# Weight tiles of the second feed-forward layer split inside the first layer's attention, and three tensors carried across the two blocks

## The diff under test

Twelve tiles are loaded, split and stored in even runs 4 to 14 of the first layer, two a run, one at a time through `x_res` (the load) and `o_hl` (the split parts). Identity, first pass's rows and a four-slot buffer for expert weight pieces live in `Shared`, outside both layers. The first layer loads the first four pieces and the first rows near its end, and its wait for the stored sums moves to the second layer's first load of sums. The passes lose the tile work.

```diff
+                        if 4 <= u < 4 + TILES1:            # program of layer0, q == 0
+                            if k in (2, 12):
+                                st.load_tile(u - 4 + k // 12)
+                            if k in (6, 18):
+                                st.split_tile(u - 4 + k // 18)
+                            if k in (11, 23):
+                                st.put_away(u - 4 + k // 23)
...
+                            if k == 17:                     # u == UNITS + 1
+                                st.fetch_expert()
...
+                def fetch_expert(self):                     # SP
+                    sp.wait_ge(pv_step, UNITS * STEPS)
+                    for g in range(SLOTS_RAW):
+                        src, dst = raw_piece(g, e_w1, e_w2, slice(0, 1), shared.pieces)
+                        sp.dma_start(dst, src).then_inc(shared.piece_in[g], 16)
...
+                def load_tile(self, j):                     # SP
+                    released(sp, self.w_r)
+                    sp.dma_start(stage, w_tiles[j]).then_inc(staged, 16)
+
+                def put_away(self, j):
+                    sp.wait_ge(gu_lo, j + 1)
+                    sp.dma_start(gu_scratch[j], raw(set_gu).rearrange("p i k n -> p (i k n)")).then_inc(scratched, 16)
+                    sp.wait_ge(down_lo, j + 1)
+                    sp.dma_start(down_scratch[j], raw(set_down).rearrange("p i n -> p (i n)")).then_inc(scratched, 16)
...
-            sp.wait_ge(sum_stored, ROWS_OUT * B)            # end of layer0's SP program
+            sp.wait_ge(applied, B * NT)
+            sp.dma_start(x_res[:], x_sorted.rearrange("(n t p) d -> n p t d", t=NT, p=P)[ORDER_OF_PASSES[0]])\
+              .then_inc(shared.rows_in, 16)
+            sp.wait_ge(scratched, 32 * TILES1)
...
+                def split_tile(self, j):                    # POOL
+                    src = stage[:, 0:KD * GU].rearrange("p (k n) -> p k n", k=KD)
+                    pool.wait_ge(gu_hi, j + 1)
+                    pool.tensor_tensor(set_gu[:, 1], src, raw(set_gu[:, 0]), ALU.subtract).then_inc(gu_lo, 1)
...
+                def split_tile(self, j):                    # DVE
+                    dve.wait_ge(down_hi, j + 1)
+                    dve.scalar_tensor_tensor(set_down[:, 1], stage[:, KD * GU:RAW_TILE], 0.5, raw(set_down[:, 0]),
+                                             ALU.mult, ALU.subtract).then_inc(down_lo, 1)
...
+                def split_tile(self, j):                    # ACT
+                    act.wait_ge(staged, 16 * (j + 1))
+                    after(act, scratched, 32 * j)
+                    act.activation(set_gu[:, 0], stage[:, 0:KD * GU].rearrange("p (k n) -> p k n", k=KD), ACT.Copy)\
+                       .then_inc(gu_hi, 1)
+                    act.activation(set_down[:, 0], stage[:, KD * GU:RAW_TILE], ACT.Copy, scale=0.5).then_inc(down_hi, 1)
...
             st.e_load(0)                                    # passes of layer1
-            for c in range(SLOTS_RAW - 1):
-                st.e_fetch(c)
             st.e_residual(0)
...
-            if 1 <= i <= 3 and g % 4 == 2:                  # before_runs
-                st.prepare(4 * (i - 1) + g // 4)
+            if i == 1 and g == 6:
+                st.split_router()
...
                 def e_load(self, i):                        # SP
                     if i > 0:
                         filled(sp, self.w_e)
-                    sp.dma_start(e_x[:], e_x_view[ORDER_OF_PASSES[i]]).then_inc(e_x_in, 16)
+                        sp.dma_start(e_x[:], e_x_view[ORDER_OF_PASSES[i]]).then_inc(e_x_in, 16)
...
                 def e_residual(self, i):
+                    if i == 0:
+                        sp.wait_ge(shared.sum_stored, NT * 16 * B)
```

More of the change, by code:

```diff
@@ L104, with layer0 @@
 GROUP_ORDER = [("up", 0)] + [g for j in range(1, COMMON) for g in (("up", j), ("down", j - 1))] + [("down", COMMON - 1)]
-def layer0(nc, x_in, wqkv, bqk, bv_row, bo, causal_in, w1, w2, b1, b2, gate, e_w2, e_b1, e_b2,
-           before_in, place_in, steps_in, ident_in, x_sorted, sum_sorted, places_out, plan_out, e_bias_out):
+def layer0(nc, shared, x_in, wqkv, bqk, bv_row, bo, causal_in, w1, w2, b1, b2, gate, e_w2, e_b1, e_b2,
+           before_in, place_in, steps_in, ident_in, e_w1, x_sorted, sum_sorted, places_out, plan_out, e_bias_out,
+           w_tiles, gu_scratch, down_scratch):
     x_view = x_in.rearrange("(n t p) d -> n p t d", t=NT, p=P)
@@ L121, in layer0 @@
         b2_sb = sb("b2", [P, KD])
-        ident = sb("ident", [P, P])
+        ident = shared.ident
         causal = sb("causal", [P, S])
         x_sb = sb("x", [P, NT, D])
-        x_res = sb("x_res", [P, NT, D])
+        x_res = shared.rows
         xt = sb("xt", [P, 2, KD, S], F32R)
@@ L133, in layer0 @@
         mrow = sb("mrow", [64, P], F32R)
-        probs = [sb(f"probs{i}", [P, 4, PROB_ROW[i]]) for i in range(PARTS)]
+        probs = [shared.pieces] + [sb(f"probs{i}", [P, 4, PROB_ROW[i]]) for i in range(1, PARTS)]
         pv_sb = [sb(f"pv_sb{i}", [P, S]) for i in range(2)]
@@ L170, in layer0 @@
         gate_raw = x_res[:, 0:EXPERTS]
+        stage = x_res[:].rearrange("p t d -> p (t d)")[:, 0:RAW_TILE]
+        o_flat = o_hl[:].rearrange("p i k s -> p (i k s)")
+        set_gu = o_flat[:, 0:2 * KD * GU].rearrange("p (i k n) -> p i k n", i=2, k=KD)
+        set_down = o_flat[:, 2 * KD * GU:2 * KD * GU + 2 * D].rearrange("p (i n) -> p i n", i=2)
         ps = ph.psum("ps", [P, 8, S])
@@ L176, in layer0 @@
         set_up = sem("set_up")
-        ident_in_sem = sem("ident_in")
+        ident_in_sem = shared.ident_in
         w_in = sem("w_in")
@@ L221, in layer0 @@
         y_free = sem("y_free")
-        sum_stored = sem("sum_stored")
+        sum_stored = shared.sum_stored
+        staged = sem("staged")
+        gu_hi = sem("gu_hi")
+        gu_lo = sem("gu_lo")
+        down_hi = sem("down_hi")
+        down_lo = sem("down_lo")
+        scratched = sem("scratched")
         def after(eng, semaphore, value):
@@ L385, in layer0, with load_tile, split_tile, put_away @@
         class Stages:
+            def load_tile(self, j): pass
+            def split_tile(self, j): pass
+            def put_away(self, j): pass
+            def fetch_expert(self): pass
             def load_x(self, n): pass
@@ L819, in maxima @@
                     act.activation(mrow[:, :], ps[0:64, w[1], 0:P], ACT.Copy).then_inc(free[w[1]], 1)
+                def split_tile(self, j):
[4 more added lines that the diff above has]
+                    act.activation(set_down[:, 0], stage[:, KD * GU:RAW_TILE], ACT.Copy, scale=0.5).then_inc(down_hi, 1)
                 def transpose_out(self, n, k, w):
                     filled(act, w)
+                    after(act, scratched, 32 * min(2 * n, TILES1))
                     act.activation(o_hl[:, 0, k], ps[:, w[1]], ACT.Copy).then_inc(o_hi, 1)
@@ L1085, with raw_piece, __init__, layer1 @@
 RAW_TILE = KD * GU + D
-def layer1(nc, x1_sorted, sum_sorted, plan, e_w1, e_w2, e_b1, e_bias, x_sorted, places_in, x_in, weights, rope_q_in, rope_k_in, band_in, w_tiles, w_router, bias, lower, spread, ident_in,
+def raw_piece(g, w1, w2, expert, slots):
+    what, c = PIECES[g % NP]
+    dst = slots[:, g % SLOTS_RAW].rearrange("p (k n) -> p k n", k=2)
+    if what == "w1":
+        cols = slice(c * HID_COMMON // 4, (c + 1) * HID_COMMON // 4)
+        return w1[expert, :, cols].rearrange("e (k p) n -> p (e k) n", p=P), dst
+    rows = slice(2 * c * P, (2 * c + 2) * P)
+    return w2[expert, rows].rearrange("e (j p) n -> p (e j) n", p=P), dst
+class Shared:
+    def __init__(self, nc, ctx):
+        ph = Phase(nc, ctx, "s")
+        self.ident = ph.sb("ident", [P, P])
+        self.ident_in = ph.sem("ident_in")
+        self.rows = ph.sb("rows", [P, NT, D])
+        self.rows_in = ph.sem("rows_in")
+        self.pieces = ph.sb("pieces", [P, SLOTS_RAW, 2 * D])
+        self.piece_in = [ph.sem(f"piece_in{i}") for i in range(SLOTS_RAW)]
+        self.sum_stored = ph.sem("sum_stored")
+def layer1(nc, shared, x1_sorted, sum_sorted, plan, e_w1, e_w2, e_b1, e_bias, x_sorted, places_in, x_in, weights, rope_q_in, rope_k_in, band_in, w_router, bias, lower, spread,
            gu_scratch, down_scratch, x_out):
@@ L1120, in layer1 @@
         o_hl = sb("o_hl", [P, 2, KD, S], F32R)
-        x3 = [sb(f"x3{i}", [P, NT, D]) for i in range(2)]
+        x3 = [sb("x30", [P, NT, D]), shared.rows]
         GU_RES, DOWN_RES = T_SHARED * 2 * KD * GU, T_SHARED * 2 * D
@@ L1157, in layer1 @@
         masked = sb("masked", [P, 2, NT, E])
-        beats = sb("beats", [P, 2, NT, E, E])
+        beats = shared.pieces[:].rearrange("p s n -> p (s n)").rearrange("p (a t e f) -> p a t e f", a=2, t=NT, e=E)
         rank = sb("rank", [P, NT, E])
@@ L1177, in layer1 @@
         spread_raw = x3[0][:].rearrange("p t d -> p (t d)").rearrange("p (j c) -> p j c", c=P)
[L1178 to L1183, removed]
+        e_raw = shared.pieces
         e_x = x3[1]
```

(59 more changed lines are left out.)

## The computation

```python
# x: (8, 512, 256), all float32
x = layernorm(x + attention0(x))   # 16 heads of 16, causal, softmax over 512
x = layernorm(x + ffn0(x))         # shared 256-1024-256 with relu, plus one of 2 experts of the same size
x = layernorm(x + attention1(x))   # 16 query heads, 4 key heads, rotary, window of +-32
x = layernorm(x + ffn1(x))         # below

def ffn1(x):                       # shared silu(gate) * up, hidden 512, and 16 experts of hidden 64
    shared = silu(x @ sg.T) * (x @ su.T) @ sd.T
    top 4 experts of the best 2 of 4 groups, weights w from the sigmoid scores, normalised
    h = silu(einsum('sc,ech->esh', x, gate_w)) * einsum('sc,ech->esh', x, up_w)
    return shared + einsum('esh,ehc->sc', h * w.T[:, :, None], down_w)
```

## The kernel as it stood

| | before |
|---|---|
| median time | 2053.81 us |
| profiled execution | 2055.03 us, its span 2053.3 us |
| PE busy | 1811.3 us (88%) |
| DVE busy | 1166.2 us (57%) |
| POOL busy | 846.2 us (41%) |
| ACT busy | 814.6 us (40%) |
| DMA | 187.94 MB, mean 92 GB/s |

### One profiled run, no edit

How to read it: one execution, slowest core, us unless ns; L and a number is a source line. 1 busy time by engine, 2 the same in 40 slices (tenths; PEclk the granted TensorE clock), 3 DMA queues, 4 the chain that set the end, 5 groups by cost and what they waited for, 6 DMA issues and landing times.

```text
span 2053.3 us, 27912 instructions
## 1 busy us (share of the span) xinstructions
PE 1811.3 (88%) x9472; PEld 1228.6 (60%) x9472; DVE 1166.2 (57%) x3554; ACT 814.6 (40%) x1564; POOL 846.2 (41%) x873
## 2 busy tenths in 40 slices
PE   4899999999999996678888978999899999999987
PEld 3465556555555555556665656666566666666666
DVE  4636556564645513256555656576666667575765
ACT  2424444444544443456434523333333333333322
POOL 1103343333335343346535444544545454544432
PEclk7658999999998998789889989999999999999998
DMA  7505332341423001567534242424242333322223
GB/s 160 108 19 78 58 63 43 63 73 43 68 52 58 23 21 44 184 228 244 167 99 112 73 150 74 111 68 121 73 117 82 97 100 88 91 71 91 82 67 98
DMA packets 122177, 187.94 MB, mean 92 GB/s; under 512 B 16692, under 2 KB 75316, under 8 KB 122036
## 3 DMA queue, kind: packets, MB, share of 16 engines
q1 hardware_dynamic: 117428, 173.56, 33.5%
q0 software_dynamic: 4608, 12.59, 1.7%
HBM read 112.16 MB, written 32.00 MB: 70 GB/s over the span
## 4 chain that ended last, share of the span: by engine, by line
PE 31%; DVE 11%; POOL 6%; ACT 4%; issue 4%; DMA 2%; SPq 1%; ACTq 0%; POOLq 0%; DVEq 0%
PE l_ps L64 16%; PE l_ps L2467 3%; PE l_ps L2637 3%; PE l_ps L2512 2%; POOL l_x L1898 2%; PE l_ps L2526 2%; DVE l_hidden L2210 1%; POOL l_rot L1831 1%; DVE l_ps L1996 1%; PE l_ps L2501 1%; POOL l_h_hl L1904 1%; PE l_ps L2621 1%; DMA l_beats<-in_f_w_dram 1%; DVE l_hidden L2191 1%; DVE l_h_hl L1933 1%
## 5 line engine op out<-in xcount | busy, mean ns | idle before, releaser
L64 PE MATMUL l_ps<-l_fxt,l_f_w 128*128 128x512 f32 x1584 | 445.7, 420 | 8.7 <-DVE l_f_w L1924 4.6
L64 PEld LDWEIGHTS l_ps<-l_fxt,l_f_w 128*128 128x128 f32 x1584 | 304.2, 199 | 88.5 <-issue 16.4
L698 DVE CUSTOM_DVE_ANT_0 l_ps<-l_ps,l_causal 128x128 f32<-128x128 f32 (+3 forms) x512 | 240.1, 514 | 139.2 <-PE l_ps L911 135.9
L808 ACT ACTIVATE l_probs<-l_ps 128x384 f32<-128x384 f32 (+1 forms) x384 | 195.4, 525 | 164.4 <-PE l_ps L924 131.5
L1904 POOL TENSOR_TENSOR l_h_hl<-l_hidden,l_h_hl 128x512 fp32r<-128x512 f32 x96 | 131.7, 1372 | 268.5 <-ACT l_h_hl L2377 268.5
L1996 DVE CUSTOM_DVE_ANT_0 l_ps<-l_ps,l_band 128x192 f32<-128x192 f32 (+1 forms) x512 | 164.2, 363 | 128.2 <-PE l_ps L2512 127.3
L580 POOL TENSOR_SCALAR_AFFINE_SELECT l_probs<-l_probs 128x512 f32<-128x512 f32 (+1 forms) x96 | 79.8, 835 | 307.6 <-ACT l_probs L808 307.5
L911 PE MATMUL l_ps<-l_k_st,l_q_st 48*128 48x128 f32 (+3 forms) x512 | 173.1, 419 | 19.8 <-issue 11.6
L924 PE MATMUL l_ps<-l_q_st,l_k_st 50*128 50x128 f32 (+3 forms) x512 | 176.1, 409 | 8.1 <-DVE l_rowmax L698 3.1
L2309 ACT ACTIVATE l_probs<-l_ps 128x320 f32<-128x320 f32 (+1 forms) x256 | 117.2, 458 | 133.4 <-PE l_ps L2501 69.1
L2637 PE MATMUL l_ps<-l_h_hl,l_f_w 128*128 128x512 f32 x576 | 154.3, 403 | 6.0 <-POOL l_h_hl L1904 6.0
(11 more groups left out here) (223 smaller groups left out, 3289.5 us busy)
## 6 DMA issues: line engine op xcount, KB each, us to landing
l_f_w<-gu_scratch SPq DMA_DIRECT2D x68, 512.0 KB, 3.3
l_beats<-in_f_w_dram SPq DMA_DIRECT2D x72, 256.0 KB, 4.2
l_f_w<-down_scratch SPq DMA_DIRECT2D x68, 256.0 KB, 3.0
l_q_st<-l_qk SPq DMA_DIRECT2D x96, 128.0 KB, 4.3
l_k_st<-l_qk SPq DMA_DIRECT2D x96, 128.0 KB, 6.4
l_q_st<-l_rot_hl SPq DMA_DIRECT2D x96, 128.0 KB, 4.3
gu_scratch<-l_q_st SPq DMA_DIRECT2D x12, 512.0 KB, 3.8
l_x<-x_sorted SPq DMA_DIRECT2D x9, 512.0 KB, 4.6
```

Of the source, the lines that this page charges most:

```text
L64: ins = pe.matmul(out, w[:, i, k, wcols], x[:, j, k, xcols], start=(n == 0), stop=(n == 3 * blocks - 1))
L698: ins = dve.tensor_tensor_reduce(out=tile, in0=tile, in1=causal[:, S - wide:S], scale=1.0, scalar=-3.0e38, op0=ALU.add, op1=ALU.max, accum ...
L808: act.activation(probs[part][:, r, 0:wide], ps[:, w[1], 0:wide], ACT.Exp, scale=HD ** -0.5)\
```

## Forecast, written ahead of the run

The prediction took TensorE to set the time in both layers. Boundary 11 us plus passes 16 us less 4 us paid in the first layer gave 23 us, from 2053.8 to about 2031 us, range 2016 to 2044 us.

## On the chip

Run time stayed within half a per cent, down by 0.4%.

The changed kernel took 2048.18 us (median of 12 runs, 2042.18 to 2060.13) against 2059.73 us for the kernel before (12 runs). The ratio, taken over fast runs, is 0.996, 95% interval 0.9941 to 0.9979: 8.2 us of 2053.8 less (4.3 to 12.1), where 23 us were forecast. The quotient of the two medians would be 0.9944, or 11.6 us; the text goes by the ratios, here and for every other run. All stages and waits are read from one trace of each kernel.

A forecast was written before the change was run, and what follows sets the result against it.

The forecast's parts named there:

- The passes: Dense passes: TensorE waits 22.8 us in six stalls for VectorE's subtraction while weight tiles are split; 16 us back.
- the step that failed: First layer, twelve tiles: other engines about half idle, so most tile work hides; 0.3 us a tile, 4 us charged.
- The rival that was named: First layer's even runs: ScalarE stands before unlanded tiles, TensorE loses 2.5 us each, 30 us; about 2068 us; slower 0.04.
- The boundary: Between the layers: earlier first rows and pieces, block not held for scattered sums, no identity reload; 11 of 21 us back.

The follow-up runs named there:

- only the carrying in place: Carried identity, rows and pieces as in the change, tile work back in the passes as in the kernel before: 2047.84 us, ratio 0.9973.
- two other kernels: The changed kernel with tile work cut to its transfers (2038.65 us, ratio 0.9911), and without GpSimd's operation on the tiles (2042.06 us, ratio 0.9907).

## Afterwards

### Why the prediction was wrong

The prediction summed three terms: 11 us back at the boundary of the layers, 16 us back in the dense passes, 4 us paid in the first layer. Measured were 5.5 us, 15 to 18 us, and by what is left over 12 to 15 us, so 8.2 us less in place of 23.

**The passes: right.** The prediction read TensorE's stalls behind VectorE there as the price of splitting tiles and expected 16 of 22.8 us back. With only the carrying in place the passes took 147.8 us up to the second attention's first copies, with the tiles gone as well 129.8 us (133.0 in two other kernels, at a lower granted clock); the stalls fell to 7.6 us.

**The first layer: the step that failed.** The prediction charged 0.3 us a tile, because the engines other than TensorE are about half idle there. That share says that they have time on average, not at the moment at which the work is put. The tile's subtraction stands in VectorE's queue between the row maxima of the scores and the split of the transposed rows, for which TensorE waits. It holds VectorE 21.8 us in twelve tiles: 9.8 us idle until ScalarE's second copy, and 12.0 us of work. Seven of the twelve subtractions ran beside GpSimd's masks and subtractions and took 1.2 to 2.2 us; the other five took 0.42 to 0.46 us, and with GpSimd's operation left out all twelve took 0.42. TensorE's waits on VectorE rose from 15.6 to 32.9 us, its idle time in the layer from 83.6 to 95.0 us.

**This is the main cause of the small gain:** with VectorE's operation on the tiles alone taken out, TensorE's waits on VectorE were 17.4 us and its idle time in the layer 87.6 us. The layer without any tile work, with only the carrying in place, had 85.6 us, so 7.4 of 9.4 us of added idle time came back. The kernel took 0.9926 of the time before in place of 0.996, 7 us less, though the two intervals overlap. With no engine splitting but all transfers kept, the idle time was 86.5 us and the ratio 0.9911, 10 us under the changed kernel. The remaining 2 to 5 us of the layer's cost are within the intervals of the ratios, and no run gives them a cause. The layer's matmul time also rose by 7.1 us at a lower granted clock (0.91 against 0.94 from 150 us on). It rose by 5.8 us with the carrying alone too (0.93), and whether the added waits have a part in the clock is not shown.

**A part of the hold falls on other operations.** VectorE's two small negations of the row maxima, which took 11.1 us over the tile runs before, took 21.0 us in the changed kernel, as they came to run beside GpSimd's operations. TensorE's waits on them rose from 0.9 to 4.3 us. With VectorE's tile operation out they took 9.9 us, with GpSimd's out still 18.3 us. The reading that fits, not tested by itself, is that they come late because VectorE is held, and then meet GpSimd's older work as well.

**GpSimd's time by itself is not the cause, though the measured time alone would say so.** With GpSimd's operation alone taken out the ratio was 0.9907, 11 us under the changed kernel, but TensorE idled 94.2 us in the layer, nearly as long as the 95.0 us of the changed kernel. The executions of that kernel ran at higher granted clocks (median 0.924 against 0.9205); at an equal clock the gain is some 4 us, an estimate from all recorded executions.

**The rival that was named was not it either.** It had ScalarE standing before tiles that have not landed. ScalarE never idled before a tile, and with the transfers alone in place TensorE's waits on VectorE were 15.3 us, against 15.6 before.

**The boundary: mechanism partly wrong, size halved.** The prediction held that the block stays open until the scattered sums have landed. In the kernel before, SyncE's waits between 812 and 846 us were these:

```profile
SPq L525 <- DMA sum_sorted<-l_x,l_places: 17.8, 1, 17.8
...
SPq L111 <- PEq L111: 3.8, 1, 3.8
```

After the sums had landed it still waited 3.8 us for the end of the block. GpSimd's own wait from its last scatter to its next instruction is 5.5 us in both kernels; first before, then after:

```profile
POOL l_k_st L1802 <- POOLq L111: 5.5, 1, 5.5
```

```profile
POOL l_k_st L1847 <- POOLq L112: 5.5, 1, 5.5
```

From VectorE's last operation to the second block's first instruction are 11.1 us in both kernels. So dropping the wait for the sums moved nothing. Only the load of the first rows left the path (15.5 to 11.3 us up to TensorE's first transpose). The preloaded pieces brought little: TensorE's wait for split pieces was 4.6 us before and 4.7 after. The first weight piece was split no sooner, and the fifth, which needs a freed slot, came late again: the last of these waits ended 12.0 us after TensorE's first transpose before and 11.4 us after. The carrying alone was worth 5.5 us (ratio 0.9973, 0.9949 to 0.9998), and 11 us lie just outside that interval.

### What to carry to other kernels

Work moved under another stage is free only if no in-order queue that feeds the busiest engine has to wait in it: count its idle time in front of the operation as well as the operation, and look at which instruction stands next in that queue. Put the operand that such an engine needs first (swapping two copies on ScalarE cut VectorE's subtraction from 1239 to 426 ns in the median, though TensorE's idle time in the layer only from 95.0 to 92.9 us), and keep subtractions of two SBUF operands on VectorE and GpSimd from running side by side. Where the time of a kernel varies with its granted clock, compare also the idle time of the busiest engine in the stage. Before crediting the removal of one wait at a barrier, check what else ends there: here GpSimd's 5.5 us outlasted the wait that was dropped.

### What the runs showed of the hardware

A VectorE subtraction of 128x256 with both sources in SBUF took 421 to 426 ns in all twelve instances without GpSimd's subtraction, and up to 2173 ns (median 1239) with it. The longest ran beside a mask and then the subtraction of GpSimd, one right after the other. In another instance VectorE's subtraction began 0.25 us after GpSimd's, which ended at 278.63 us of the changed kernel's trace, and ended itself at 278.90 us, 0.27 us later. The Trainium skill, page "SBUF — State Buffer", section "SBUF: two separate sides", says that the two engines share a port pair as an exclusive lock: of a VectorE operation with two SBUF inputs and a GpSimd operation that reads SBUF, the one that starts first has it for the whole instruction, and the other is blocked. By that rule the trace agrees in kind; VectorE's end 0.27 us after GpSimd's is less than the 0.42 us that the operation takes alone, and why is open. VectorE's negations of 128x32 were held as well: 0.18 us at the shortest, 2.94 us beside a run of GpSimd operations that followed each other without a gap. The same section says that a transfer cannot be slowed by a compute operation nor the other way round; the run with transfers only is in line with this, with 15.3 us of waits on VectorE against 15.6 before.

The time goes with TensorE's granted clock: the ten executions of the kernel without GpSimd's part run from 2027.48 us at 0.929 to 2054.96 us at 0.916. Two first layers without tile work, that of the kernel before and that of the carrying alone, ended at 818.1 and 826.0 us, with TensorE 83.6 and 85.6 us idle. Idle time and waits tell a small change of a stage better than its end does.
